# Relaying the scratch arrays of a sparse-attention layer, storing the query once, and reordering TensorE's rounds

**Profile.** The page is one execution under the profiler, slowest core; times in us unless marked ns, Lnnn a source line. Parts: engine busy times, 40 slices in busy tenths (PEclk is TensorE's granted clock), DMA queues, the critical chain, the costliest instruction groups (busy, mean ns, idle before and its releaser), DMA issues. The chain is left out here.

```text
span 3120.4 us, 40129 instructions
## 1 busy us (share of the span) xinstructions
PE 2370.3 (76%) x14497; PEld 1658.8 (53%) x14497; DVE 1801.9 (58%) x2714; ACT 1411.3 (45%) x2471; POOL 1013.1 (32%) x1378
## 2 busy tenths in 40 slices
PE   4999982766667448778778778778779778778889
PEld 4777761533334125555556556456556455556567
DVE  9776640244444146666657657567667566666645
ACT  1343330122222235556546556456556456556653
POOL 0000030333333024434434444334434344344420
PEclk7899996678777569889889889889889889889999
DMA  2000063122232211211121221211211211212246
GB/s 84 1 1 1 0 177 119 73 104 102 101 117 106 83 51 63 71 68 67 67 70 65 71 71 63 70 66 68 71 67 68 70 67 68 70 64 70 72 130 194
DMA packets 140009, 234.90 MB, mean 75 GB/s; under 512 B 28336, under 2 KB 36912, under 8 KB 139312
## 3 DMA queue, kind: packets, MB, share of 16 engines
q1 hardware_dynamic: 139824, 232.47, 21.6%
HBM read 153.72 MB, written 78.71 MB: 74 GB/s over the span
## 5 line engine op out<-in xcount | busy, mean ns | idle before, releaser
L1225 PE MATMUL ps<-ident_sb,prob 128*128 128x128 f32 x4096 | 609.1, 292 | 356.5 <-ACT pt L1280 356.5
L1225 PEld LDWEIGHTS ps<-ident_sb,prob 128*128 128x128 f32 x4096 | 464.8, 147 | 573.0 <-ACT pt L1280 369.1
L1272 ACT ACTIVATE prob<-ps,nmax 128x1024 f32<-128x1024 f32 x512 | 571.2, 1116 | 428.5 <-DVE wl L1317 428.3
L1314 DVE TENSOR_REDUCE nmax<-ps 128x1 f32<-128x1024 f32 x512 | 623.9, 1219 | 134.4 <-PE ps L1217 128.7
L1280 ACT ACTIVATE pt<-ps 128x512 f32<-128x512 f32 x768 | 460.5, 600 | 358.9 <-PE ps L1225 358.5
L1241 PE MATMUL ps<-pt,v_all 128*64 128x256 f32 x4096 | 500.8, 387 | 0.9 <-DVE pt L1338 0.9
L1217 PE MATMUL ps<-k_hi,qa 64*128 64x512 f32 x2048 | 431.9, 459 | 60.2 <-DMA qa<-q_scr 52.7
L1374 POOL TENSOR_TENSOR wl<-wl,nmax_w 128x768 f32<-128x768 f32 x128 | 187.7, 1466 | 606.6 <-DVE nmax_w L1355 606.6
L1241 PEld LDWEIGHTS ps<-pt,v_all 128*64 128x64 f32 x4096 | 273.0, 137 | 158.5 <-issue 47.1
L1217 PEld LDWEIGHTS ps<-k_hi,qa 64*128 64x128 f32 x2048 | 215.3, 206 | 154.0 <-DMA qa<-q_scr 55.3
L1338 DVE COPY pt<-ps 128x512 f32<-128x512 f32 x256 | 177.1, 692 | 205.0 <-PE ps L1225 205.0
(11 more groups left out here) (163 smaller groups left out, 3390.1 us busy)
## 6 DMA issues: line engine op xcount, KB each, us to landing
qa<-q_scr SPq DMA_DIRECT2D x512, 128.0 KB
q_scr<-qh SPq DMA_DIRECT2D x32, 512.0 KB, 2.8
q_scr<-ql SPq DMA_DIRECT2D x32, 512.0 KB, 2.8
c_scr<-c_st SPq DMA_DIRECT2D x64, 256.0 KB, 2.3
c_sb<-c_scr SPq DMA_DIRECT2D x64, 256.0 KB, 9.9
r_sb<-r_scr SPq DMA_DIRECT2D x128, 128.0 KB, 2.9
o_scr<-o_t SPq DMA_DIRECT2D x64, 256.0 KB, 3.0
o<-o_scr SPq DMA_DIRECT2D x64, 256.0 KB, 3.0
```

The costliest lines, as they stand in the source:

```text
L1225: ins = pe.transpose(ps[:, 4 + half, (cc % 4) * P:(cc % 4 + 1) * P], prob[:, v % NU, cc * P:(cc + 1) * P], ident[:])
L1272: act.activation(prob[:, u % NU], ps[:, s0:s0 + 2, :].rearrange("p a n -> p (a n)"), ACT.Exp, bias=nmax[:, u % NU:u % NU + 1], accum_out=s ...
L1314: dve.tensor_reduce(nmax[:, u % NU:u % NU + 1], src, X, ALU.max, negate=True).then_inc(max_done, 1)
```

**Starting point.**

- median of 3 runs: 3126.4 us (3125.43 to 3129.82)
- profiled execution: 3122.5 us, span 3120.4 us, mean granted clock 0.864
- busy share of the span: PE 76%, PEld 53%, DVE 58%, ACT 45%, POOL 32%
- first and last score product of attention (L1217): 1110.9 us, 2979.7 us
- from 680 to 1160 us: 46 rotations (L1044), two in a step of the query phase
- 2000 to 2200 us: busy: PE 160.71, DVE 125.83, ACT 113.17, POOL 85.01 us; clock 0.91; DMA share 0.19
- 720 to 800 us: busy: PE 48.63, DVE 31.39, ACT 19.74, POOL 28.70 us; clock 0.79; DMA share 0.26

**Reference program.**

```python
H, HKV, D, BS, WIN = 32, 8, 64, 64, 64          # 4 query heads share a key head
q = apply_rope((x @ W_q)); k = apply_rope((x @ W_k)); v = x @ W_v   # pairs (2i, 2i+1) turned
kc = k_blocks @ W_ck; vc = v_blocks @ W_cv       # 16 blocks of 64 tokens, each to one vector
out_c = softmax(q @ kc.T * scale) @ vc           # compressed
out_s = softmax(q @ k.T * scale) @ v             # all 1024 keys
out_w = softmax(where(window, q @ k.T * scale, -inf)) @ v
gates = softmax(x @ W_gate)
out = (gates[0] * out_c + gates[1] * out_s + gates[2] * out_w) @ W_o
return x + out * silu(mlp(x))
```

**Change tried.**

- q_scr holds the rotated query once, in fp32; attention loads it (load_q) into qf and splits it there, ScalarE the high part (q_high), GpSimd the low part (q_low). Both scratch arrays keep their two halves of the rotation side by side for each row.
- SyncE in attention: a block's load_q waits for the split two blocks earlier instead of its scores, and the key loads move behind the reciprocals' store and load.
- The compressed logits are plain fp32 products of the rotated query with the compressed keys, already laid out by query; the split, the eviction lc and its transposes go. All compressed keys (kcb) and values (vcb) are laid out ahead of the loop; the two value products of a step run on different rows of the array; c_scr is stored by ScalarE's queue, one store in a step. The loop on the chip becomes straight code.
- TensorE's round in attention: scores, transposes, scores, transposes, values of two tiles, where it was scores, scores, transposes, values, transposes. ScalarE's copies follow.

```diff
-    q_scr = dram("q_scr", [HKV, B, 2, 2, P, T], F32)
-    k_scr = dram("k_scr", [2, B, 2, 2, P, T], F32)
+    q_scr = dram("q_scr", [HKV, B, P, 2, T], F32)
+    k_scr = dram("k_scr", [2, B, 2, P, 2, T], F32)
...
     def query_phase():
...
+                for h in range(REP):
+                    r = D * (h // 2) + NBLK * h
+                    sp.dma_start(vcb[r:r + NBLK, :, D * (h % 2):D * (h % 2) + D], vc).then_inc(vcb_in, 16)
+                for j in range(NJ):
+                    g, b, half = place(j)
+                    sp.wait_ge(q_sum, j + 1)
+                    sp.dma_start(q_scr[g, b, :, :, half * CH:(half + 1) * CH], ab[:, j % 4]).then_inc(q_stored[j % 4], 16)
...
+                def logits(j):
...
+                    for t in range(4):
+                        for e in range(2):
+                            ins = pe.matmul(ps[:, 4, t * D:(t + 1) * D], ab[:, j % 4, e, t * P:(t + 1) * P], kcb[:, B * g + b, e, :],
+                                            start=(e == 0), stop=(e == 1))
...
+                    for hp in range(2):
+                        rows = slice(D * hp, D * hp + D)
+                        ins = pe.matmul(ps[:, 6 + hp, :], vcb[rows, B * g + b, :], pc[rows, j % 2, :], start=True, stop=True)
...
     def attention_phase():
...
-                def load_qa(y):
+                def load_q(y):
                     g, b, pair = stage(8 * y)
                     hf = y % 2
+                    if y >= 2:
+                        sp.wait_ge(q_lo, y - 1)
                     for h in range(2):
                         r = 32 * (2 * pair + h)
-                        for part in range(2):
-                            src = q_scr[g, b, part, :, r:r + 32, hf * CH:(hf + 1) * CH]
-                            for half in range(2):
-                                sp.dma_start(f32(qa[D * half:D * half + D, hf, h, part]), src).then_inc(qa_in[hf], 16)
+                        src = q_scr[g, b, r:r + 32, :, hf * CH:(hf + 1) * CH].rearrange("i e t -> (i e) t")
+                        for half in range(2):
+                            sp.dma_start(qf[D * half:D * half + D, hf, h], src).then_inc(qf_in[hf], 16)
...
                 for y in range(NB + 2):
                     if y + 2 < NB:
-                        sp.wait_ge(s_ready, 8 * (y + 1))
-                        load_qa(y + 2)
-                        if y % 4 == 3 and y // 4 + 2 < 2 * HKV:
-                            load_k(y // 4 + 2)
...
+                        load_q(y + 2)
                     if 1 <= y < NB + 1:
                         store_r(y - 1)
                         load_c(y - 1)
                         load_r(y - 1)
+                    if y < NB and y % 4 == 3 and y // 4 + 2 < 2 * HKV:
+                        sp.wait_ge(s_ready, 8 * (y + 1))
+                        load_k(y // 4 + 2)
...
-                    if live(u):
-                        score(u)
-                        score(u + 1)
-                    if live(u - LT):
-                        turn(u - LT)
+                    for n in range(2):
+                        if live(u):
+                            score(u + n)
+                        if live(u - LT):
+                            turn(u - LT + n)
                     if live(u - LV):
                         values(u - LV)
-                    if live(u - LT):
-                        turn(u - LT + 1)
...
+                def q_high(y):
+                    act.wait_ge(qf_in[y % 2], 64 * (y // 2 + 1))
+                    need(act, s_ready, 8 * (y - 1))
+                    act.activation(qa[:, y % 2, 0], qf[:, y % 2], ACT.Copy).then_inc(q_hi, 1)
...
+                def q_low(y):
+                    pool.wait_ge(q_hi, y + 1)
+                    pool.tensor_tensor(qa[:, y % 2, 1], qf[:, y % 2], f32(qa[:, y % 2, 0]), ALU.subtract).then_inc(q_lo, 1)
...
                 for q in range(NQ):
                     if q >= 1:
                         mix(q - 1)
                     shift(q)
+                    if q % 2 == 0 and q // 2 + 1 < NB:
+                        q_low(q // 2 + 1)
                     if q % 2 == 1 and q >= 5:
                         final((q - 5) // 2)
```

More of the change, by code:

```diff
@@ L655, in _ @@
                     for b in range(B):
-                        src = k_scr[g // 4, b, :, :, 32 * (g % 4):32 * (g % 4) + 32, :].rearrange("l e i t -> (l e) i t")
-                        sp.dma_start(f32(kx[:, 2 * g + b, :]), src).then_inc(x_in, 16)
+                        for part in range(2):
+                            src = k_scr[g // 4, b, part, 32 * (g % 4):32 * (g % 4) + 32].rearrange("i e t -> (i e) t")
+                            sp.dma_start(f32(kx[D * part:D * part + D, 2 * g + b, :]), src).then_inc(x_in, 16)
                 sp.wait_ge(wcl_done, 1)
@@ L711, in _ @@
                     for h in range(4):
[L712 to L717, removed]
+                        dve.tensor_copy(kc_all[32 * h:32 * h + 32, e, :], ps[32 * e:32 * e + 32, 7, 0:NK])
     def query_phase():
         NJ = HKV * 4
+        NG = B * HKV
         with ExitStack() as c:
-            vcb = sb("vcb", [P, 2, 2, P], F32, c)
-            c_st = sb("c_st", [P, 2, CH], F32, c)
-            sb("room_below_wq", [P, 2 * KT * HKV * D - 4 * P - 2 * CH], F32, c)
+            vcb = sb("vcb", [P, NG, P], F32, c)
             sb("room_of_wq", [P, KT, H * D], F32, c)
@@ L761, in query_phase, with live, place @@
             pc_out = sem("pc_out", c)
[L762 to L765, removed]
+            cc_ready = sem("cc_ready", c)
+            cc_out = sem("cc_out", c)
             cc_stored = [sem(f"cc_stored{n}", c) for n in range(2)]
             blk = c.enter_context(nc.Block())
[L769 to L789, removed]
+            L_LT, L_PROB, L_PT, L_C, L_OUT, L_STORE = 2, 3, 4, 5, 6, 7
+            def live(j):
+                return 0 <= j < NJ
+            def place(j):
+                return j // 4, j // 2 % 2, j % 2
             @blk.sync
@@ L793, in _ @@
                 sp.dma_start(rot[:], a["rot_q"]).then_inc(q_in, 16)
[L795 to L818, removed]
@@ L819, in _ @@
-                sp.wait_ge(vcb_zero, 1)
-                steps(sp, step)
+                sp.wait_ge(zeroed, 1)
+                vc = vc_scr.rearrange("m p d -> (m p) d").rearrange("(g n) d -> n g d", n=NBLK)
+                for h in range(REP):
[5 more added lines that the diff above has]
+                    sp.dma_start(q_scr[g, b, :, :, half * CH:(half + 1) * CH], ab[:, j % 4]).then_inc(q_stored[j % 4], 16)
@@ L821, in _ @@
                 for n in range(4):
-                    sp.wait_ge(q_stored[n], 2 * 16 * (NJ // 4))
-                for hp in range(2):
-                    sp.wait_ge(cc_stored[hp], 16 * NJ)
+                    sp.wait_ge(q_stored[n], 16 * (NJ // 4))
             @blk.tensor
             def _(pe):
[L828 to L831, removed]
-                    pe.wait_ge(pc_out, j + 1)
[L833 to L837, removed]
@@ L894, in _, with project @@
-                steps(pe, step)
-            def w_view(g, kt):
-                return raw[:, kt, bass.ds(g * REP * D, REP * D)].rearrange("p (h i e) -> p e h i", h=REP, e=2)
-            def splits(it, k, on):
-                return on(0) and k % 4 == 2 and not (isinstance(it, int) and it == NJ // 8 - 1 and k == 6)
-            def buffer_free(eng, j, m, n4, past):
-                if past(4):
-                    eng.wait_ge(q_stored[m % 4], 32 * n4)
-                    eng.wait_ge(lc_ready, j - 3)
+                def project(j):
+                    g, b, half = place(j)
+                    if j % 4 == 0:
+                        pe.wait_ge(wql_done, g + 1)
+                    if j >= 2:
+                        pe.wait_ge(q_rot, j - 1)
+                    cols = slice(b * T + half * CH, b * T + (half + 1) * CH)
+                    for e in range(2):
+                        n = 0
+                        for kt in range(KT):
+                            for w, x in three(kt, wq[0][:, g % 2, kt, e, :], wq[1][:, g % 2, kt, e, :],
+                                              xh[:, kt, cols], xl[:, kt, cols]):
+                                ins = pe.matmul(ps[:, 2 * (j % 2) + e, :], w, x, start=(n == 0), stop=(n == 5))
+                                n += 1
+                    ins.then_inc(q_ready, 1)
@@ new lines, in logits @@
+                def logits(j):
+                    g, b, half = place(j)
+                    pe.wait_ge(q_sum, j + 1)
+                    if j == 0:
+                        pe.wait_ge(kcb_ready, REP)
+                    if j >= 1:
+                        pe.wait_ge(c_shift, j)
+                    for t in range(4):
+                        for e in range(2):
+                            ins = pe.matmul(ps[:, 4, t * D:(t + 1) * D], ab[:, j % 4, e, t * P:(t + 1) * P], kcb[:, B * g + b, e, :],
+                                            start=(e == 0), stop=(e == 1))
+                    ins.then_inc(lt_ready, 1)
```

(187 more changed lines are left out.)

140 lines of the change are left out of this document (26 added, 114 removed).

**Estimate beforehand.** Attention was taken to set most of the time, through VectorE's r_sb wait behind query loads. Sum: 3126 - 385 (attention) - 190 (query stage) - 5 (smaller things) = 2546 us, range 2430 to 2720.

**Outcome.** Run time went down by 24.8%.

The kernel takes 2351.98 us (median of four runs, 2347.79 to 2352.79), 0.7517 of before (95% interval 0.7504 to 0.753): 776 us less, where 580 were forecast, and below the range. The profiled execution has a span of 2350.8 us; the mean granted clock rose from 0.864 to 0.958.

A forecast was written before the change was run, and what follows sets the result against it.

The forecast's parts named there:

- forecast -385 us: Attention stage: nearly all of VectorE's 377 us wait for r_sb goes; 1.5 us less in each of 256 rounds.
- forecast no change: Attention rounds: the new order leaves TensorE's work in a round as it is, floor near 5.5 us.
- The 5.8 us counted for a round: Attention: expected length of a round of two tiles after the change, 1.5 us less than the 7.3 us before.
- forecast -5 us for all small things: Smaller starts and evictions, taken together: -5 us.
- forecast -190 us: Query stage: 32 steps, each 6 us shorter, from about 15.6 us to 9.5 us.
- the 9.5: Query stage: expected step in us after the change, set by VectorE's work and 1 MB of stores.
- VectorE's 7 us: Query stage: VectorE's 2.4 us of rotation and its softmax, together some 7 us in a step.
- the rival, transposes held up by ScalarE's copies: Attention: TensorE waits on copies, round 8 us, query stage gains only 100 us, 3206 us total; chance of slower 0.03.

**Why the prediction was wrong in its size, and partly in its reasons.**

**Main cause of the outcome.** The 776 us come first from the layout of the two scratch arrays: with it alone the kernel took 2598.0 us, 526 less. Of these, 462 us lie in attention (1406.5 us instead of 1868.8) and 47 at the start of the compression; the query loop gained nothing (428.0 us instead of 418.0). Nearly all of the other 250 us come from the reworked query stage, which takes 291 us less than with the layout alone, while attention gives 46 back. Before, a load's outermost dimension was 2 (query and keys in attention, the two halves of the rotation) or 4 (kx); after, its rows form one dimension of 64. While kx was loaded the DMA engines were 0.26 busy at 102 GB/s before and 1.01 at 228 GB/s after: 0.26 of 16 engines is 4.2, for loads with four outermost rows. While the query loads of a block were issued the share was 0.13 at 50 GB/s before, 2.1 of 16 engines for loads with two, and with the layout alone 0.45 at 140 GB/s. Eight loads of 128 KB took 12.4 us to issue before, and 5.4 us with the layout alone. The Trainium skill, page "DMA: Bandwidth & Descriptors", section "Why a DMA increments its semaphore by 16 and not by 1", says that a DMA runs on the largest number of engines, up to 16, that divides the slowest dimension above 1 of both its access patterns. The trace agrees with 0.26 for 4 of 16 and 0.13 for 2 of 16.

**Attention: forecast -385 us, measured -416 us; the wait was the right one, its cause was not.** The forecast read that VectorE's 377 us of waiting for r_sb, the reciprocal sums loaded again as rows, open the hole in the rounds, and that was so: after, the wait is gone. It gave the credit to halved query loads that are asked a block earlier. Neither was needed, and the layout, which did it, has no term in the sum. With the layout alone, twice the bytes and the old order, the wait for r_sb was gone too and attention took 1406.5 us instead of 1868.8. With the new order alone, reciprocals ahead of the query loads, the kernel took 3090.0 us, only 34 less: the r_sb wait vanished, and TensorE waited 391 us for the query instead. The row to read was not who stood first in the queue but how long each entry held it: 12.4 us for 1 MB. That -416 lies near -385 is in part luck: the layout alone gave -462, and the new order of the rounds took 49 back.

**The order of the rounds: forecast no change, measured 49 us lost.** The forecast took TensorE's work in a round as unchanged by its order. With the old order put back into the kernel after, it took 2303.1 us instead of 2352.0, and a round 5.51 us instead of 5.71, TensorE without a gap at full clock in both. So the change gains 49 us less than it could. The 5.8 us counted for a round were near the 5.67 measured (1452.4 us over 256 rounds) for another reason; with the old order it would be 5.48.

**The compression's start: forecast -5 us for all small things, measured -47 us for kx.** The 60.2 us for which TensorE waited before on kx, the keys loaded for the compression, had no term of their own, and no reason was given for that. The wait fell to 11.3 us, and to 11.2 with the layout alone.

**The query stage: forecast -190 us, measured -302 us; this term pushed the time out of the range: without its excess of 112 us the kernel would have ended at 2464 us, inside.** 234.5 us come from the loop and 67.1 from its end. The forecast had read a step as 15.6 us; by first and last rotation it was 13.5 (418.0 us over 31 steps). The longer step hid part of the miss: 13.5 less the 9.5 that were counted for after would have given 128 us, not 190. The step is 5.9 us after, and the 9.5, said to be set by VectorE's 7 us and 1 MB of stores, failed in three places. First, TensorE was left out, and it sets the step: from 580 to 729 us after it was busy without a gap at granted clock 1.00, VectorE for 127.32 of the 149 us. Second, 1 MB of stores was taken to bound a step; at 5.9 us a step the DMA engines moved 173 GB/s and nothing waited for the stores. Third, VectorE was busy 5.1 us a step and not 7: the durations of its rows before add up to 6.0 us, and they contain waiting. The product of a mere 128 x 16 had a mean of 1.56 us from 680 to 1160 us before. The timeline before shows why: beside a subtraction on GpSimd it takes 2.03 us and ends 0.03 us after it, and where GpSimd has no work it takes 0.17 us:

```profile
799.37 2.35 POOL L931 TENSOR_TENSOR ql<-q_ab,qh 128x1024 fp32r<-128x1024 f32 x1
...
799.72 2.03 DVE L1026 TENSOR_TENSOR mc<-mc,gate_c 128x16 f32<-128x16 f32 x1
...
1048.31 0.17 DVE L1026 TENSOR_TENSOR mc<-mc,gate_c 128x16 f32<-128x16 f32 x1
```

The Trainium skill, page "SBUF — State Buffer", section "SBUF: two separate sides", has VectorE and GpSimd share a pair of ports that the first comer keeps for its whole instruction; a VectorE operation with two inputs in SBUF needs the pair against a GpSimd operation that reads SBUF. The trace agrees (2.03 us beside GpSimd's subtraction, 0.17 us where GpSimd is idle).

What made the step 13.5 us is settled in part. With the loads of vcb, the compressed values, asked earlier alone it was 11.0 us, with a second buffer for the compressed output as well 9.6: 3.9 us were a chain of waits on SyncE's one queue, where vcb and the stores of the compressed output stood behind the query's stores. With the split and its third store put back into the new kernel a step rose from 5.9 to 7.6 us: 1.65 us came with the split and its store. VectorE was busy 7.0 us of that step instead of 5.1, since two products with both inputs in SBUF grew from 0.54 to 1.56 us on the mean beside GpSimd's subtraction; the store was not tried apart from the split. If these parts add up, some 2.0 us (9.6 - 7.6) are not separated: the logits without their copy and transposes, the two value products side by side in two banks, and the straight code came together and were not tried one by one, nor was the granted clock, 0.79 in the loop before and 1.00 after. The cause of the 67 us at the loop's end stays open as well: with the layout alone it shrank by 20, and in the whole change 42 us lie in the compressed steps that follow the last rotation (the last value product starts 57.8 us after it before, 15.8 us after the change).

**What held.** The kernel is faster, and the wait for r_sb was the thing to remove; no part of the new work on ScalarE and GpSimd in attention shows as a wait of more than the 13.1 us at the stage's start; and the rival, transposes held up by ScalarE's copies, did not come: TensorE's transposes wait 3.9 us in all for them.

**What to carry to other kernels.**

When a small transfer lands late, look at how long the entries ahead of it held the queue, and at the DMA share while they ran: a share of a quarter while such loads fill the queue went here with four outermost rows, and the outermost dimension of the access pattern is the first thing to change; a new order only moved the wait. When a floor is added up, count every engine, TensorE too. A duration that is far too long for its shape can contain a wait: before adding it to a floor, look at what the neighbouring engine ran until the moment it ended. Where TensorE is without a gap, try the order of its groups by itself: here an order that hid no wait cost 49 us.

**What the runs showed that was not expected.**

- Loads with four outermost rows moved 102 GB/s at a DMA share of 0.26, the same bytes with 64 rows 228 GB/s at 1.01. Loads with two moved 50 GB/s at 0.13.
- Interleaving the six score products of one tile with transposes costs TensorE 0.20 us in a round of 5.51 us, with no gap on the engine in either order; the twelve scores take 1.79 us in two groups and 1.58 us in one. The two groups bring one more change between products of 64 rows and of 128 rows in a round. That this change is the cost was argued, not measured by itself.
- A VectorE product of 128 x 16 lasted 2.03 us beside a GpSimd subtraction of 2.35 us, and 0.17 us with GpSimd idle.
